# Expert up products with stationary weights, a split down product and four buffers for scaled rows, in a two-block model kernel

## What was changed

- `up`: the weights are stationary and the tokens move (128 columns). The hidden rows come out with channels in the partitions: the first 112 channels of both halves in one bank, the last 64 of both on partition halves 0 to 63 and 64 to 127 beside them. The bank alternates between two.
- `hidden_T` and its copy on VectorE leave; `hidden` works on 112 partitions by 2 x 128, and writes the last 64 channels twice, on both partition halves.
- `down`: for each half of the output columns one product over 112 channels and one over 64, each 64 on its own row half; the two output halves go to two banks.
- The last 64 rows of the second weights are loaded for these two row halves; an expert's second weights come in four transfers instead of two.
- `ye` has four buffers; a scaling waits for the add four experts back. The zero fill of the tables is split in two transfers each.
- Banks are dealt anew; `weighted` waits for the normalisation that reads the bank it now shares.

```diff
-        carve(4 * (W13 + 2 * D))
+        W2 = D + P
+        carve(4 * (W13 + W2))
...
+        ye = v3(carve(SLOTS * D), SLOTS, D)
...
+        h_bank = (PS[1], PS[7])
+        y_bank = (PS[2], PS[3])
...
-                for rows in (slice(0, 80), slice(80, IC)):
-                    sp.dma_start(w2r[u][rows].rearrange("p c n -> p (c n)").unsqueeze(1), w2_v[u, rows, group, :])\
+                for at, col, c, rows, cols in ((0, 0, 0, slice(0, IC), slice(0, D)),
+                                               (IC, 0, 1, slice(0, IA - IC), slice(0, D)),
+                                               (0, D, 1, slice(IA - IC, IC), slice(0, P)),
+                                               (P - IB, D, 1, slice(IA - IC, IC), slice(P, D))):
+                    n, m = rows.stop - rows.start, cols.stop - cols.start
+                    sp.dma_start(w2r[u][at:at + n, col:col + m].unsqueeze(1), w2_v[u, c, rows, group, cols])\
                       .then_inc(s_wm[u], 16)
...
-                                             ye[:, e % 2, :], None, compute_op=ALU.add)\
+                                             ye[:, e % SLOTS, :], None, compute_op=ALU.add)\
...
-                nc.scalar.activation(th[:, u % 2, :], PS[1][:, 0:INTER], ACT.Tanh, scale=0.5).then_inc(s_th, 1)
+                h1 = h_bank[u % 2][0:IA, 0:4 * P].rearrange("p (c n) -> p c n", c=2)[:, :, 0:P]
+                nc.scalar.activation(th[0:IA, u % 2, :, :], h1, ACT.Tanh, scale=0.5).then_inc(s_th, 1)
...
-                nc.scalar.activation(ye[:, u % 2, :], PS[3][:, 0:D], ACT.Copy, scale=gate).then_inc(s_y, 1)
+                for c in range(2):
+                    last = nc.scalar.activation(ye[:, u, c * P:(c + 1) * P], y_bank[c][:, 0:P], ACT.Copy, scale=gate)
+                last.then_inc(s_y, 1)
...
-                scale_out(g * SLOTS + u, u, g * 32 + 16 * (1 + u // 2), gate)
+                scale_out(g * SLOTS + u, u, g * 32 + 16 * (FILLS - 1 + u // 2), gate)
...
+                bank = h_bank[u % 2]
+                g, h = ge[:, u % 2, :, :], hm[:, u % 2, :, :]
                 dve.wait_ge(s_th, e + 1)
-                nc.vector.scalar_tensor_tensor(ge[:, u % 2, :], th[:, u % 2, :], 1.0, PS[1][:, 0:INTER],
-                                               ALU.add, ALU.mult).then_inc(s_ge, 1)
+                h1 = bank[0:IA, 0:4 * P].rearrange("p (c n) -> p c n", c=2)[:, :, 0:P]
+                nc.vector.scalar_tensor_tensor(g[0:IA], th[0:IA, u % 2, :, :], 1.0, h1, ALU.add, ALU.mult)\
+                  .then_inc(s_ge, 1)
                 dve.wait_ge(s_ge, e + 1)
-                nc.vector.scalar_tensor_tensor(hm[:, u % 2, :], ge[:, u % 2, :], 0.5,
-                                               PS[1][:, INTER:2 * INTER], ALU.mult, ALU.mult).then_inc(s_hm, 1)
...
+                nc.vector.scalar_tensor_tensor(h[0:IA, 0, :], g[0:IA, 0, :], 0.5, bank[0:IA, P:2 * P],
+                                               ALU.mult, ALU.mult)
+                for rows in (slice(0, IB), slice(P - IB, P)):
+                    last = nc.vector.scalar_tensor_tensor(h[rows, 1, :], g[0:IB, 1, :], 0.5,
+                                                          bank[P - IB:P, 2 * P:3 * P], ALU.mult, ALU.mult)
+                last.then_inc(s_hm, 1)
...
-                product(PS[1][:, 0:2 * INTER],
-                        [(xeT[:, u % 2, c, :], w13r[u % SLOTS][:, c, :]) for c in range(DC)]).then_inc(s_hp, 1)
-
-            def hidden_T(e, u):
+                w = w13r[u % SLOTS]
+                for k in range(2):
+                    product(h_bank[u % 2][0:IA, k * P:(k + 1) * P],
+                            [(w[:, c, k * INTER:k * INTER + IA], xeT[:, u % 2, c, :]) for c in range(DC)])
+                for c in range(DC):
+                    for k in range(2):
+                        last = nc.tensor.matmul(h_bank[u % 2][k * IB:(k + 1) * IB, 2 * P:3 * P],
+                                                w[:, c, k * INTER + IA:(k + 1) * INTER], xeT[:, u % 2, c, :],
+                                                start=(c == 0), stop=(c == DC - 1), skip_group_check=True)
+                last.then_inc(s_hp, 1)
+
+            def down(e, u):
+                w, h = w2r[u % SLOTS], hm[:, u % 2, :, :]
                 pe.wait_ge(s_hm, e + 1)
                 for c in range(2):
-                    last = nc.tensor.transpose(PS[2][0:IC, c * P:(c + 1) * P],
-                                               hm[:, u % 2, c * IC:(c + 1) * IC], ident)
-                last.then_inc(s_hTp, 1)
-
-            def down(e, u):
-                pe.wait_ge(s_hT, e + 1)
-                product(PS[3][:, 0:D], [(heT[:, u % 2, c, :], w2r[u % SLOTS][:, c, :]) for c in range(2)])\
-                    .then_inc(s_yp, 1)
+                    nc.tensor.matmul(y_bank[c][:, 0:P], h[0:IA, 0, :], w[0:IA, c * P:(c + 1) * P],
+                                     start=True, stop=False, skip_group_check=True)
+                for c, rows in enumerate((slice(0, IB), slice(P - IB, P))):
+                    last = nc.tensor.matmul(y_bank[c][:, 0:P], h[rows, 1, :], w[rows, D:D + P],
+                                            start=False, stop=True, skip_group_check=True)
+                last.then_inc(s_yp, 1)
...
+                if g is not first_group:
+                    pe.wait_ge(s_nrm, g * NORM)
```

More of the change, by code:

```diff
@@ L43 @@
 IC = INTER // 2
+IA, IB = 112, 64
 SROWS = [128, 128, SHARED - 256]
@@ L54 @@
 FC = FF // P
+SLOTS = 4
 CONST = {}
@@ L177, in block_kernel @@
         ring_at = used[0]
-        carve(4 * (W13 + 2 * D))
-        w13r = [v3(carve(W13, at=ring_at + r * (W13 + 2 * D)), DC, 2 * INTER) for r in range(4)]
-        w2r = [v3(carve(2 * D, IC, at=ring_at + r * (W13 + 2 * D) + W13), 2, D) for r in range(4)]
+        W2 = D + P
+        carve(4 * (W13 + W2))
+        w13r = [v3(carve(W13, at=ring_at + r * (W13 + W2)), DC, 2 * INTER) for r in range(4)]
+        w2r = [carve(W2, at=ring_at + r * (W13 + W2) + W13) for r in range(4)]
         q32 = v3(carve(2 * N, at=ring_at), 2, N)
@@ L202, in block_kernel @@
         xe = v3(carve(4 * TAB), 4, TAB)
+        ye = v3(carve(SLOTS * D), SLOTS, D)
         xeT = carve(2 * D).rearrange("p (r c n) -> p r c n", r=2, c=DC)
[L204 to L208, removed]
+        th, ge, hm = [carve(2 * 2 * P).rearrange("p (r c n) -> p r c n", r=2, c=2) for _ in range(3)]
         den_at = used[0]
@@ L260, in block_kernel @@
         PS = [ctx.enter_context(nc.psum_tensor(f"ps{i}", [P, 512], F32)) for i in range(8)]
+        h_bank = (PS[1], PS[7])
+        y_bank = (PS[2], PS[3])
+        oT_bank = (PS[5], PS[6])
+        x1_bank = (PS[4], PS[0])
         s_x = [sem(f"x_loaded{i}") for i in range(B)]
@@ L323, in block_kernel @@
         s_hm = sem("hidden_done")
-        s_hTp = sem("hT_in_psum")
-        s_hT = sem("hT_copied")
         s_yp = sem("y_in_psum")
@@ L403, in block_kernel @@
         NG = B * 8
+        FILLS = 2
         NORM = 9
@@ L407, in block_kernel @@
         oT_at = [(), (0, 1, 2), (3, 4, 5), (6, 7)]
-        SLOTS = 4
         UNITS = B * TPB * 2
@@ L452, in weights @@
                   .then_inc(s_wm[u], 16)
-                for rows in (slice(0, 80), slice(80, IC)):
-                    sp.dma_start(w2r[u][rows].rearrange("p c n -> p (c n)").unsqueeze(1), w2_v[u, rows, group, :])\
+                for at, col, c, rows, cols in ((0, 0, 0, slice(0, IC), slice(0, D)),
[4 more added lines that the diff above has]
+                    sp.dma_start(w2r[u][at:at + n, col:col + m].unsqueeze(1), w2_v[u, c, rows, group, cols])\
                       .then_inc(s_wm[u], 16)
             w13_v = w_13.rearrange("(g u) p c n -> u p g (c n)", u=SLOTS)
-            w2_v = w_2.rearrange("(g u) p c n -> u p g (c n)", u=SLOTS)
+            w2_v = w_2.rearrange("(g u) p c n -> u c p g n", u=SLOTS)
             sp.wait_ge(s_gate, 1)
@@ L517, in _ @@
             for i in range(2):
-                sp.wait_ge(s_sc[i], 16 * (1 + E // 2))
+                sp.wait_ge(s_sc[i], 16 * (FILLS + E // 2))
                 for b in range(B):
@@ L553, in _ @@
             for i in range(2):
-                nc.gpsimd.dma_start(routed[i].rearrange("(r p) d -> p r d", p=P),
-                                    zero[:, 0:D].rearrange("p (a d) -> p a d", a=1).broadcast_to([P, PAD // P, D]))\
-                  .then_inc(s_sc[i], 16)
+                for rows in (slice(0, N), slice(N, PAD)):
+                    n = (rows.stop - rows.start) // P
+                    nc.gpsimd.dma_start(routed[i][rows, :].rearrange("(r p) d -> p r d", p=P),
+                                        zero[:, 0:D].rearrange("p (a d) -> p a d", a=1).broadcast_to([P, n, D]))\
+                      .then_inc(s_sc[i], 16)
             def split_v(b):
@@ L606, in routed_add @@
                 pool.wait_ge(s_y, e + 2)
-                pool.wait_ge(s_sc[e % 2], 16 * (1 + e // 2))
+                pool.wait_ge(s_sc[e % 2], 16 * (FILLS + e // 2))
```

(38 more changed lines are left out.)

## What the kernel has to compute

```python
xf = x.reshape(-1, D)                              # N = 1024, D = 256
scores = jax.nn.softmax(xf @ gate_w.T, axis=-1)    # E = 64 experts
gate_vals, idx = jax.lax.top_k(scores, 6)
# buf (E, 128): the tokens of each expert; row N is a row of zeros
xe = xpad[buf]
h = jax.nn.silu(jnp.einsum('ecd,eid->eci', xe, w1)) * jnp.einsum('ecd,eid->eci', xe, w3)
ye = jnp.einsum('eci,edi->ecd', h, w2)
# each row times its gate value, summed back into its token
op = ye[fe, pc] * keep[:, None]
routed = (op * gate_vals.reshape(-1)[:, None]).reshape(N, 6, D).sum(axis=1)
```

## The kernel as it stood

| | |
|---|---|
| time, median of 3 runs | 555.18 us (552.7 to 558.36) |
| time of the profiled execution | 555.0 us |
| its span, first to last instruction | 552.9 us |
| TensorE busy | 447.3 us (81%) |
| VectorE busy | 340.2 us (62%) |
| GpSimd busy | 269.1 us (49%) |
| ScalarE busy | 220.6 us (40%) |
| granted TensorE clock, mean | 0.923 |
| DMA moved | 78.50 MB in 46,052 packets |

### Its profile

The page is one execution under the profiler, slowest core; times in us unless marked ns, Lnnn a source line. Parts: engine busy times, 40 slices in busy tenths (PEclk is TensorE's granted clock), DMA queues, the critical chain, the costliest instruction groups (busy, mean ns, idle before and its releaser), DMA issues.

```text
span 552.9 us, 9429 instructions
## 1 busy us (share of the span) xinstructions
PE 447.3 (81%) x2672; PEld 279.5 (51%) x2672; DVE 340.2 (62%) x915; ACT 220.6 (40%) x584; POOL 269.1 (49%) x246
## 2 busy tenths in 40 slices
PE   3879583388888989888898888889389799979957
PEld 1554433145555555555555445578133385646536
DVE  5799998735454544545555544531847747768774
ACT  2454413144434444344445443430174643443422
POOL 6161200506666756667666666731165122357663
PEclk9898696569999979999999999999689989999998
DMA  8521494418988879898888888933500000000002
GB/s 314 200 107 47 125 307 106 126 57 224 242 236 230 223 185 240 214 250 231 232 231 223 239 226 221 231 40 84 198 1 1 0 0 1 2 2 2 1 2 76
DMA packets 46052, 78.50 MB, mean 142 GB/s; under 512 B 11129, under 2 KB 26841, under 8 KB 45337
## 3 DMA queue, kind: packets, MB, share of 16 engines
q1 hardware_dynamic: 32552, 52.72, 30.2%
q0 software_dynamic: 13472, 25.44, 21.5%
HBM read 62.37 MB, written 14.97 MB: 140 GB/s over the span
## 4 chain that ended last, share of the span: by engine, by line
PE 35%; POOL 28%; issue 22%; ACT 5%; DVE 5%; DMA 3%; POOLq 0%; DVEq 0%; ACTq 0%
PE ps L1433 25%; POOL routed L608 16%; POOL big L601 11%; PE ps L1719 3%; PE ps L1738 3%; DMA routed<-big 2%; PE ps L1438 1%; DVE big L1410 1%; ACT big L884 1%; PE ps L1731 1%; DMA big<-routed 1%; DVE stats L976 1%; DMA xs<-in_x 1%; ACT xnT L719 1%; ACT big L882 1%
## 5 line engine op out<-in xcount | busy, mean ns | idle before, releaser
L1433 PE MATMUL ps<-big 128*128 128x32 bf16 (+5 forms) x1152 | 234.9, 353 | 20.4 <-ACT big L811 12.9
L1433 PEld LDWEIGHTS ps<-big 128*128 128x128 f32 (+3 forms) x1152 | 152.6, 164 | 81.5 <-ACT big L811 30.4
L601 POOL DMA_INDIRECT big<-tok_tab,big x64 | 63.6, 993 | 112.1 <-ACT big L811 77.4
L608 POOL DMA_INDIRECT routed<-big x64 | 102.0, 1594 | 33.0 <-issue 18.5
L1146 DVE SCALAR_TENSOR_TENSOR big<-big,ps 128x176 f32<-128x176 f32 x64 | 21.6, 338 | 87.0 <-ACT big L806 87.0
L1433 PE MATMUL ps<-xnT,big 128*128 128x512 f32 (+1 forms) x104 | 56.6, 705 | 4.5 <-ACT big L747 2.4
L811 ACT ACTIVATE big<-ps,big 128x256 f32<-128x256 f32 x64 | 30.3, 474 | 73.1 <-DMA routed<-big 64.6
L801 ACT ACTIVATE big<-ps 128x256 f32<-128x256 f32 x64 | 24.6, 384 | 59.0 <-PE ps L1438 58.6
L1154 DVE COPY big<-ps 88x256 f32<-88x256 f32 x64 | 26.8, 419 | 33.9 <-PE ps L1547 33.5
L1438 PE MATMUL ps<-cst,big 128*128 128x128 f32 x144 | 29.0, 288 | 17.4 <-DMA big<-tok_tab,big 14.6
L1433 PEld LDWEIGHTS ps<-xnT,big 128*128 128x128 f32 (+1 forms) x104 | 22.6, 224 | 33.1 <-issue 31.5
(11 more groups left out here) (196 smaller groups left out, 653.8 us busy)
## 6 DMA issues: line engine op xcount, KB each, us to landing
big<-in_w SPq DMA_DIRECT2D x64, 352.0 KB
big<-in_w SPq DMA_DIRECT2D x64, 160.0 KB
big<-q_dram SPq DMA_DIRECT2D x144, 32.0 KB
big<-idx_dram POOLq DMA_DIRECT2D x4, 1024.0 KB, 6.7
routed<-big POOLq DMA_DIRECT2D x2, 1152.0 KB, 10.4
big<-routed SPq DMA_DIRECT2D x4, 512.0 KB, 5.7
q_dram<-big SPq DMA_DIRECT2D x24, 64.0 KB, 1.8
tok_tab<-xn SPq DMA_DIRECT2D x1, 1280.0 KB, 8.2
```

What stands on the lines that cost most here:

```text
L601: nc.gpsimd.indirect_dma_start(xe[:, e % SLOTS, :], None, tok_tab, bass.IndirectOffsetOnAxis(ap=sidx[:, e:e + 1], axis=0))\
L608: nc.gpsimd.indirect_dma_start(routed[e % 2], bass.IndirectOffsetOnAxis(ap=sidx[:, e:e + 1], axis=0), ye[:, e % 2, :], None, compute_op=AL ...
L1433: last = nc.tensor.matmul(o, w, m, start=(n == 0), stop=(n == len(pairs) - 1))
```

## Expected

It took the adds' ring through two buffers as the loop's bound, with three limits of about 3.2 us behind it; at 3.4 us an expert, 64 times 0.2 us saves 13 us, giving 542 us, range 528 to 559 us.

## Measured

The edit cost 2.5% of the run time.

The changed kernel takes 565.36 us (565.22 to 569.19, 4 runs) against 555.83 us before (the table's three runs and one more): a ratio of 1.025, 95% interval 1.020 to 1.030. It is 9.5 us slower.

The account below looks back on a forecast made before the run.

Parts of the forecast that it names:

- The adds' ring through two buffers sets the loop, and four buffers take its wait away, with at most 26 us to win: Expert loop: ScalarE's scaling waits 62.7 us for adds to land; four buffers remove this, at most 0.4 us per expert.
- The loop ends at 355.25 us, 3.61 us an expert: Expert loop: adds run from 124.26 us until the last starts to land at 355.25 us, 231 us for 64 experts.
- TensorE loses two transposes and comes out between level and 0.4 us worse: Expert loop: transposes (0.42 us with latency) leave, eight product instructions become 24; level at best, 0.4 us worse at worst.
- GpSimd's 3.20 us: Expert loop: floor of gather, add and gaps, from adds 3.20 us apart where nothing held them up; TensorE stands close.
- the best case of 529 us: Expert loop: each expert falls to the floor of 3.2 us, bringing the kernel near 529 us.
- The smaller rows lengthen the landing of the adds: Second weights' DMA in the expert loop: smaller rows, same bytes, engines 0.88 busy; adds land later, no separate size given.
- The strongest way to a slower time, 564 us: Expert loop: smaller DMA rows and 24 weight loads make TensorE or transfers the limit, 3.75 us; slower by over 1%: 0.19.

## Afterwards

### Why the prediction was wrong

The forecast was 542 us (528 to 559); the kernel took 565.4 us. The main cause of the slower kernel is the four small transfers, above all their issue on SyncE's queue. The second weights of each expert come in four transfers instead of two, and their issue takes 2.10 us per expert instead of 0.79 us. That fills the queue that also brings the first weights and the attention's q rows. With the same kernel and one transfer per expert the time is 546.2 us, inside the forecast's range; with four it is 565.4 us. The 19 us between them are more than the whole loss of 9.5 us. In the profiled executions 5.1 us of them are a later first add and 13.9 us the loop's first 60 steps, where TensorE waits 13.4 us for weights with four transfers and not at all with one.

The change is three parts that can be priced in this order, from runs of about 555 us for the kernel before. The four buffers alone bring it to 533.2 us (22 us gained). The new products, with the second weights laid out by the host and loaded in a single transfer, bring it to 546.2 us (13 us lost, with the new layout and banks in the price). The four small transfers bring it to 565.4 us (19 us lost). The prices depend on the order: with the old products and the four buffers, small transfers of the same sizes cost 41 us (573.9 us).

Point by point:

- *The adds' ring through two buffers sets the loop, and four buffers take its wait away, with at most 26 us to win.* The mechanism was right: 22 us with the buffers alone, and the wait of 62.7 us is gone from the trace. It is the one part of the change that gained. That 22 us came out close to 26 us is in part luck: an expert went from 3.94 us to 3.60 us, where the prediction had 3.61 us and 3.20 us.
- *The loop ends at 355.25 us, 3.61 us an expert.* A misreading. The chain's row at that time belongs to add 59 of 64; the last add starts at 379.25 us, and the first 60 steps take 3.94 us each. It put the loop nearer its floor than it was.
- *TensorE loses two transposes and comes out between level and 0.4 us worse.* The term was near the mark in size. Up and down products, begin to end, went from 2.21 us to 2.7 us (from the first up product at 275.10 us to the next transposes at 277.81 us). With 0.25 us of transposes gone that is about 0.25 us worse. But TensorE did not stand close to GpSimd's 3.20 us. It was busy 48.04 of 56 us, 3.4 us of each 3.94 us, before the change; with the queue relieved it was busy 59.5 of 60 us, at 15.0 us for four experts, 3.75 us each. So the best case of 529 us was out of reach of the new products.
- *The smaller rows lengthen the landing of the adds.* The landing itself was not measured in the changed kernel, but the wait for landed adds all but vanished (1.5 us for GpSimd, 2 times), and the mean busy share of the DMA engines hardly moved between 120 and 350 us (0.87 before, 0.86 after). This is the step that failed. The prediction saw the smaller rows of the second weights, asked what they do to the engines that move the bytes, and put the queue that issues the transfers at nothing without a reason. The trace of the kernel before had the rows: 0.35 us and 0.79 us per expert and 3.42 us of q rows per group. In the change that is 4 x (0.4 + 2.1) + 3.44, about 13.4 us, and some 15 us with the gaps of about 0.2 us around each batch; the trace shows 15.6 to 15.8 us from one group's q rows to the next at first (128.66, 144.37, 160.01, 175.82 us), with hardly a wait in between, and up to 16.1 us later, but for one group of 19.2 us. The sum is not all of it. The q rows, 3.4 us of issue, stand ahead of weights that are needed next: with the second weights laid out by the host and loaded in four transfers of 32 rows (556.7 us) the queue paused 28.0 us for the down products, and TensorE still waited behind the q rows in 13 groups.
- *The queue's other cost, the start.* The weights of the first four experts are issued ahead of the attention's rows. With eight more transfers there (77.6 to 89.3 us instead of 78.0 to 83.9) the first q rows move from 99.39 to 104.93 us and the first add from 124.26 to 128.39 us. With one transfer per expert the first add starts at 123.33 us.
- *The strongest way to a slower time, 564 us.* It had TensorE or the transfers as the limit, at 3.75 us an expert. One half was right, the transfers became the limit, but by their issue and not by the engines that carry them. That the number came out is luck: 3.75 less 3.61 us, 64 times, gives its 9 us, but an expert went from 3.94 to 3.97 us, and most of the loss came from the later start, the last steps and the rest of the kernel.

A queue that is solid in the trace is a known sign. The Trainium skill, "Perfetto Trace Analysis", section "What 'DMA-bound' means", counts the issuing engine's sequencer as a limit of its own, seen as a track of solid DMA slices. The trace agrees: the queue waited 14.9 us for the down products where it had waited 94.6 us. The Trainium skill, "DMA: Bandwidth & Descriptors", section "Issuing engines are not separate DMA queues", calls the time to start a DMA "usually small relative to the DMA itself". For one transfer this case agrees: the second weights in one transfer took 0.33 us to issue and 4.4 us from issue to landing (medians). What told here was the sum on one queue: about 2.5 us of issue for the weights of an expert that takes 3.97 us.

What stays open: of the 19 us of the four small transfers, 10.6 us came with four transfers of 32 large rows (556.7 us). The remaining 8.6 us go with the smaller, uneven shapes. Their issue is longer (2.10 against 1.82 us), and a slower landing is not seen: TensorE started a median 3.4 us after the issue of the weights behind the q rows, and 3.9 us with the large rows. Nor need all of it be the transfers: in the profiled executions 3.5 us of the difference between the two lie behind the last add, where both do the same work. Two things were not run. Issuing the four transfers from another engine's queue would have tested the issue by itself. And the up products wait for one count of all of their expert's weights; a count of their own for the first weights might give back part of the loss.

### What to carry to other kernels

When a change splits a transfer, add up the issue time of its queue over one turn of the loop, with everything else on that queue, before asking about bytes, and see what stands on the queue ahead of the transfer that is needed next. A layout that wants four pieces in the chip's memory can be laid out by the host as one image: here that was worth 19 us. And when a change bundles a relief (four buffers, 22 us) with a rearrangement (13 us) and its loads (19 us), time the relief alone: it was the whole gain.

### What the runs showed of the hardware

- An issue on SyncE's queue in the loop mostly took between 0.28 us (32 KB of q rows) and about 0.5 us, with some 0.2 us before the next: 2.10 us for four transfers of 88, 24, 64 and 64 rows, 1.82 us for four of 32 rows each, 0.33 us for one of 128 rows (1.5 KB each).
- A wait of TensorE in the loop could cost more than its length. After 2.2 us without weights the granted clock was 0.59 for the next 3.6 us, and eight products took 3.75 us instead of 2.30 us. Idle time alone did not bring this. From 120 to 350 us TensorE was idle for 30.4 us in the kernel before, at a mean clock of 0.98; for 14.5 us in the change, at 0.98; for 22.9 us with half of the up products left out, at 0.81; and for 32.1 us with the old products, the four buffers and the small transfers, at 0.86. The last two had the longest waits for weights: up to 3.4 and 3.5 us, against 0.6 us before and 2.7 us in the change. The stretch in the kernel before, then in the last:

```profile
120.00:350.00 230.00, 199.56 (x932) 122.78 (x931) 118.18 (x381) 103.56 (x292) 148.35 (x115) 0.98 0.87 226
```
```profile
120.00:350.00 230.00, 197.86 (x849) 129.72 (x846) 109.05 (x343) 93.74 (x263) 134.94 (x104) 0.86 0.81 204
```

- The short products were not all alike. Eight instructions with 112-column weights took 1.05 us from their start to that of the next line, eight with 64-column weights on two column halves 0.59 us; whether by overlap of the halves or by their shorter weight loads was not parted. One expert's lines in the kernel with one transfer per expert:

```profile
264.06 1.13 PE L1441 MATMUL ps<-big 128*112 128x128 f32 x8
265.11 0.66 PE L1555 MATMUL ps<-big 128*64 128x128 f32 x8
265.70 0.71 PE L1564 MATMUL ps<-big 112*128 112x128 f32 x4
266.34 0.49 PE L1567 MATMUL ps<-big 64*128 64x128 f32 x4
```

The two down lines, four instructions each, took 0.64 us and 0.43 us in the same way: 0.16 us an instruction over 112 rows, 0.11 us over 64 rows on the two row halves.
